# Graph layer and routed experts on one core: transposing tile loads, the table and the last join cut into pieces, and whole-tile operations from tile 16

## The chip, the cores and the metric

The kernel runs on one core of one Trainium2 chip. The metric is the device time of a run in microseconds. The kernel before took 677.31 us in the median of three runs (674.11 to 677.7).

## What is computed

`x` is 16 batches of 512 rows of 128 numbers. The reference adds two residual branches to it.

```
x = x + gnn(layernorm(x))            # 8 Euler steps with a 512x512 matrix, folded into matrix powers
x = x + ffn(layernorm(x)):
    probs = softmax(flat @ router_w.T)            # 8192 tokens, 8 experts
    the two best experts per token, gates scaled to sum 1
    y = w2[e] @ (silu(w1[e] @ t) * (w3[e] @ t))   # hidden size 341, for the chosen two
    out = sum of gate * y
```

## The kernel before, in words

**First part, to about 332 us.** Four groups (`NG`) of four batches go through `body(g, tail)`, which also finishes the group ahead of it: `s2` with its two products, the layer norm of the second branch, the router and `place`, which gives each token two rows in a DRAM buffer `slots`. POOL (GpSimd) writes there by index, in 32 scatters a group (`scatter`, L444, 128 rows each, one for each column of 128 tokens and each of the two choices), which `group_moves` and `scatters` cut into 16 pieces of two. A row of `slots` is 137 words: the high and low fp16 halves of 128 numbers, the row of the result, and eight gates.

**Tile loop, about 340 to 635 us.** Each expert has a region in `slots`, and 71 tiles (`NTILES`) of 256 rows (`SLOT`) cover them. A small table `tabi` (first row and expert of each tile) is worked out on VectorE in three parts (`table_counts`, `table_places`, `table_copy`) as soon as two, three and four groups have been placed. The parts cover tiles 0 to 23, 24 to 39 and 40 to 70. `load_tiles` on SyncE loads a tile (L374) into a ring of eight places, once the result of eight tiles back has been written out. Tiles from 24 on wait for all scatters of group 2, tiles from 40 on for all of group 3.

For each tile:
- TensorE, `early`: four transposes (L1493) to PSUM, then the load of the tile's expert number into a register (L1495). ScalarE copies the result to `XT` (`xt`, L676).
- TensorE, `front`: three thirds (`HC`) of the hidden size, each with six matmuls of 256 columns (L1535 to L1537) into one PSUM bank: three for `w1`, three for `w3`.
- For each third ScalarE's silu (L704), VectorE's product (`whole`, L1219), ScalarE's high half (L522) and VectorE's low half (`lo`, L1224).
- TensorE, `back`: 18 matmuls of 128 columns (L1260 to L1262).
- ScalarE, `y_out` (L720): twice 128 columns times the gate into a ring of four places `Y`. It waits until the tile four back has been put.
- POOL, `put_tile` (L504): two indirect DMAs to `ybuf`.

`tiles_loop` writes this order for ScalarE, VectorE and TensorE: in `step(t)` `early(t + 2)`, `front(t + 1)`, `back(t)`. The first 16 tiles are written out, and ahead of each stands `between(t)`, in which the rest of group 3's work is cut up: its norm (ScalarE `ln2_norm`, `ln2_hi` for chunks 2 and 3 at tiles 0 and 1), router (tiles 2 to 4), choices (`first_choice` and `second_choice`, tiles 4 and 5), `gates` (6), `place` (8) and the table's second and third part (9 to 15). The norm's scale comes from POOL (`ln2_rstd`, L466 and L468), where it stands between the scatters of group 2. POOL starts with the puts after all 32 scatters of group 2, and from tile 9 (`first_move`) it adds the 32 scatters of group 3, two to each of two out of three tiles.

**The end, to 675 us.** Once everything is put, `ybuf` is loaded in eight blocks, added in pairs and to `X`, and stored.

## Time and profile before

| what | value |
|---|---|
| median of three runs | 677.31 us |
| the profiled execution | 677.22 us, its span 675.4 us |
| mean granted TensorE clock in it | 0.947 of full speed |
| busy share of PE, DVE, ACT, POOL | 85%, 62%, 58%, 48% |
| matmuls | 4953, 426 from each of lines 1535 to 1537 |
| POOL's indirect DMAs | 142 puts (mean 974 ns), 128 scatters (mean 1010 ns) |

How to read it: the busy share of PE counts modelled ends of pipelined matmuls, so that a busy PE need not be at its peak. A row of the timeline gives start, duration, engine, line and what is done; in brackets stands how long the engine was idle before it and what ended that. "issue" is idle time for which the profile shows nothing that was waited for. Times of start count from the start of the span.

### The profile page before, as it was taken

The page shows a single profiled execution, that of the slowest core. Times are in us where ns is not written, and L with a number is a line of the kernel's source. Part 1 is how long each engine was busy: PE and PEld are TensorE (multiplying, and loading weights), DVE is VectorE, ACT ScalarE, POOL GpSimd, SP SyncE. Part 2 cuts the span into 40 slices and gives each one's busy share as a digit, 9 for nine tenths or more (in the row PEclk, how much of TensorE's full clock was granted, in tenths as well). Part 3 has the DMA queues.
Part 4 walks back from the last instruction along what each step waited for, and adds up shares of the span by engine and source line. Part 5 has one row for each costly group of instructions (what it writes and reads, how often), then busy time and mean ns, then how long its engine had stood idle before and what let it go on. Part 6 is the DMA issues. An engine that isn't in the chain of part 4 may idle for free.

```text
span 675.4 us, 15691 instructions
## 1 busy us (share of the span) xinstructions
PE 570.8 (85%) x4953; PEld 389.4 (58%) x4954; DVE 420.6 (62%) x1386; ACT 389.7 (58%) x1042; POOL 321.7 (48%) x365
## 2 busy tenths in 40 slices
PE   4988889999999999999875889996998999999300
PEld 1545535545544554555434778885977889899200
DVE  4966554575757666575864479762655676666264
ACT  2443544457533743376107987884877898899200
POOL 2100010031074755567377746777777765556400
PEclk9999989999999999999996989997999999999755
DMA  7522400000010010101041222244333333322398
GB/s 225 169 103 84 142 1 1 1 0 1 2 51 18 34 34 30 39 18 43 25 118 42 57 73 72 85 122 116 85 86 85 103 99 84 81 80 57 125 366 287
DMA packets 34190, 54.76 MB, mean 81 GB/s; under 512 B 7061, under 2 KB 24853, under 8 KB 32714
## 3 DMA queue, kind: packets, MB, share of 16 engines
q1 hardware_dynamic: 25498, 35.79, 18.0%
q0 software_dynamic: 8640, 18.30, 8.2%
q8 instruction: 29, 0.48, 0.3%
q14 instruction: 23, 0.19, 0.1%
HBM read 31.59 MB, written 24.58 MB: 83 GB/s over the span
## 4 chain that ended last, share of the span: by engine, by line
PE 47%; DVE 14%; POOL 13%; ACT 11%; DMA 7%; issue 6%; SPq 1%; ACTq 0%; POOLq 0%; DVEq 0%
PE ps L1260 11%; PE ps L1261 11%; PE ps L1262 11%; POOL slots L444 7%; POOL ybuf L504 5%; PE ps L1535 4%; PE ps L1537 4%; PE ps L1536 4%; ACT XR L522 2%; ACT xn L532 2%; DMA B<-ybuf 1%; DMA Z<-ybuf 1%; PE ps L1493 1%; DMA ybuf<-xn,B 1%; DVE Z L833 1%
## 5 line engine op out<-in xcount | busy, mean ns | idle before, releaser
L504 POOL DMA_INDIRECT ybuf<-xn,B x142 | 138.2, 974 | 74.1 <-ACT xn L720 42.4
L444 POOL DMA_INDIRECT slots<-pay,idx x128 | 129.3, 1010 | 73.2 <-DVE idx L1015 36.2
L1219 DVE SCALAR_TENSOR_TENSOR stage<-ps,stage 128x256 f32<-128x256 f32 x213 | 86.0, 423 | 84.6 <-ACT stage L704 82.0
L1535 PE MATMUL ps<-XT,W 128*128 128x256 f16 x426 | 119.4, 280 | 11.0 <-DVE stage L1219 7.3
L1537 PE MATMUL ps<-XT,W 128*128 128x256 f16 x426 | 119.1, 280 | 0.0
L1536 PE MATMUL ps<-XT,W 128*128 128x256 f16 x426 | 119.0, 279 | 0.0
L704 ACT ACTIVATE stage<-ps 128x256 f32<-128x256 f32 x213 | 78.4, 390 | 22.9 <-PE ps L1537 20.9
L433 POOL TENSOR_TENSOR rstd<-var,mhalf 128x4 f32<-128x4 f32 x18 | 21.4, 1192 | 136.6 <-DVE var L748 136.4
L1260 PE MATMUL ps<-W,B 128*128 x426 | 78.0, 222 | 2.9 <-ACT xn L720 1.8
L522 ACT ACTIVATE B<-stage 128x256 f16<-128x256 f32 (+1 forms) x214 | 75.2, 416 | 5.9 <-DVE stage L1219 5.6
L1261 PE MATMUL ps<-W,B 128*128 x426 | 77.7, 222 | 0.0
L1262 PE MATMUL ps<-W,B 128*128 x426 | 77.3, 221 | 0.0
L1224 DVE TENSOR_TENSOR B<-stage,B 128x256 f16<-128x256 f32 x213 | 77.1, 417 | 0.0
L522 ACT ACTIVATE Z<-ps 128x128 f16<-128x128 f32 (+1 forms) x128 | 28.4, 274 | 72.0 <-PE ps L1262 71.6
L522 ACT ACTIVATE XT<-ps 128x512 f16<-128x512 f16 (+1 forms) x87 | 58.7, 675 | 5.9 <-PE ps L1493 5.9
L1535 PEld LDWEIGHTS ps<-XT,W 128*128 x426 | 42.4, 100 | 22.6 <-issue 16.4
L1260 PE MATMUL ps<-B,Xh 128*128 128x512 f16 x128 | 48.5, 379 | 2.8 <-DVE B L818 2.8
L720 ACT ACTIVATE xn<-ps,B 128x128 f32<-128x128 f32 x142 | 43.5, 358 | 10.3 <-DMA ybuf<-xn,B 7.8
L1262 PE MATMUL ps<-B,Xh 128*128 128x512 f16 x128 | 48.5, 379 | 0.0
L1261 PE MATMUL ps<-B,Xh 128*128 128x512 f16 x128 | 48.5, 379 | 0.0
L582 ACT ACTIVATE xn<-X,shift,rstd 128x128 f32<-128x128 f32 x64 | 26.3, 483 | 38.5 <-POOL shift L468 38.5
L899 DVE SCALAR_TENSOR_TENSOR X<-ps,X 128x128 f32<-128x128 f32 x64 | 19.1, 298 | 47.3 <-ACT Z L522 47.3
(221 smaller groups left out, 1310.8 us busy)
## 6 DMA issues: line engine op xcount, KB each, us to landing
B<-slots SPq DMA_DIRECT2D x71, 137.0 KB, 2.3
Z<-ybuf SPq DMA_DIRECT2D x4, 1024.0 KB, 8.9
out_rows<-X SPq DMA_DIRECT2D x8, 512.0 KB, 5.8
stage<-in_w_t SPq DMA_DIRECT2D x2, 1364.0 KB
ybuf<-xn,B POOLq DMA_INDIRECT x142
slots<-pay,idx POOLq DMA_INDIRECT x128, 2.4
U<-ybuf SPq DMA_DIRECT2D x2, 1024.0 KB, 8.8
B<-ybuf SPq DMA_DIRECT2D x2, 1024.0 KB, 10.1
```

What stands on the lines that cost most here:

```text
L444: nc.gpsimd.indirect_dma_start(out=slots, out_offset=bass.IndirectOffsetOnAxis(ap=places[:, k, tt:tt + 1], axis=0), in_=rows[:, tt, :], in ...
L504: nc.gpsimd.indirect_dma_start(out=ybuf, out_offset=bass.IndirectOffsetOnAxis(ap=XS[:, u, a, D:D + 1], axis=0), in_=Y[:, u % NY, a, :], in ...
L522: copy = lambda o, i, sc=1.0: nc.scalar.activation(o, i, ACT.Copy, scale=sc)
L704: nc.scalar.activation(sil[:, q, c], ps[:, c, 0:SLOT], ACT.Silu, scale=p2(-SW)).then_inc(s(f"sil{c}"), 1)
L1219: v.scalar_tensor_tensor(hf[:, q, c], ps[:, c, SLOT:2 * SLOT], p2(-SW), sil[:, q, c], ALU.mult, ALU.mult).then_inc(s(f"h_whole{c}"), 1)
L1224: return v.tensor_tensor(Hh[:, q, 1, c], hf[:, q, c], Hh[:, q, 0, c], ALU.subtract)
L1260: mm(out_ap, lhs(0), rhs(0), start=first, stop=False)
L1261: mm(out_ap, lhs(0), rhs(1), start=False, stop=False)
L1262: return mm(out_ap, lhs(1), rhs(0), start=False, stop=last)
L1535: mm(o, hi, XTf[:, q, 0], start=True, stop=False)
L1536: mm(o, hi, XTf[:, q, 1], start=False, stop=False)
L1537: ins = mm(o, lo, XTf[:, q, 0], start=False, stop=True)
```

## The change

1. **Tile loads.** The load of a tile becomes two DMAs on SyncE: a transposing one for the 256 fp16 numbers of each row (`dma_start_transpose` to `XTf`, now a ring of eight), and a plain one for the other nine words (`REST`). The transposes of TensorE and the copy of ScalarE (`xt`) are gone. The transposing load waits until `front` of eight tiles back is done (`h_done2`), the plain one as before. SyncE waits for `v_done` before the first. The expert's register is loaded in `early`, now without transposes.
2. **The table's first part and the join.** `table_counts(0)`, `table_places(0)`, `table(0)` and `table_copy(0)` go into the last `body`. `front(0)` comes right after the first product of `s2`; the four chunks of the second product (`s2(NG - 1, True, (t,))`), of `x2_chunk` and of group 3's norm go into `between` of tiles 0 to 5. On POOL the last eight pieces of group 2's scatters and the four `ln2_rstd` go between the puts of tiles 0 to 3. Router, choices, gates and `place` of group 3 move three tiles later (to 5 to 11), and `first_move` from 9 to 12. The second and third part of the table stay at tiles 9 to 15.
3. **From tile 16.** `front(t)` writes to one of two sets of three PSUM banks (`banks`). Silu, product, high and low half are one operation each for the whole tile, with 768 columns. The loop's step is `front(t + 2)`, `back(t)`, `late(t + 2)` (ScalarE's high half), `early(t + 3)`.

```diff
@@ load_tiles (SyncE)
+                        sp.wait_ge(s("h_done2"), t - UNROLL + 1)
+                    sp.dma_start_transpose(XTf[:, u], slots.bitcast(F16)[bass.ds(r, SLOT), 0:2 * D]).then_inc(s(f"xt{u}"), 16)
+                    if t >= UNROLL:
                         sp.wait_ge(s(f"put{u % NY}"), 32 * ((t - UNROLL) // NY + 1))
-                    sp.dma_start(XS[:, u], slots[bass.ds(r, SLOT), :].rearrange("(p a) w -> p a w", a=2)).then_inc(s(f"xs{u}"), 16)
+                    sp.dma_start(XS[:, u], slots[bass.ds(r, SLOT), D:].rearrange("(a p) w -> p a w", a=2)).then_inc(s(f"xs{u}"), 16)
@@ POOL
-            for q in range(NC):
-                ln2_rstd(NG - 1, q)
-                group_moves(NG - 2, 8 + 2 * q, 10 + 2 * q)
-            first_move = 9
+            first_move = 12
             for t in range(NTILES):
+                if t < NC:
+                    ln2_rstd(NG - 1, t)
+                    group_moves(NG - 2, 8 + 2 * t, 10 + 2 * t)
                 if t == first_move:
@@ tiles_loop
+            for t in range(WIDE):
+                between(t)
+                if t + 2 <= WIDE:
+                    early(t + 2, (t + 2) % UNROLL)
+                if t + 1 < WIDE:
+                    front(t + 1, (t + 1) % UNROLL)
+                if t + 2 >= WIDE:
+                    early(t + 3, (t + 3) % UNROLL)
+                    front(t + 2, (t + 2) % UNROLL)
+                back(t, t % UNROLL)
+                if t + 2 >= WIDE:
+                    late(t + 2, (t + 2) % UNROLL)
             def step(t, u):
-                    early(t + 2, (u + 2) % UNROLL)
-                if not isinstance(t, int) or t + 1 < NTILES:
-                    front(t + 1, (u + 1) % UNROLL)
+                    front(t + 2, (u + 2) % UNROLL)
                 back(t, u)
+                    late(t + 2, (u + 2) % UNROLL)
+                    early(t + 3, (u + 3) % UNROLL)
@@ ScalarE: between, silu, late
-                if t < 2:
-                    ln2_norm(NG - 1, t + 2)
-                    ln2_hi(NG - 1, t + 2)
-                if t == 2:
+                if 1 <= t < 1 + NC:
+                    ln2_norm(NG - 1, t - 1)
+                    ln2_hi(NG - 1, t - 1)
+                if t == 5:
                     rt_evac(NG - 1, 0)
                     rt_evac(NG - 1, 1)
-                if t == 3:
+                if t == 7:
                     rt_evac(NG - 1, 2)
                     rt_evac(NG - 1, 3)
-                if t == 5:
+                if t == 8:
                     expo(NG - 1)
+                    act.wait_ge(s(f"h_done{HC - 1}"), t + 1)
+                    nc.scalar.activation(sil[:, q], banks(u)[:, :, 0:SLOT], ACT.Silu, scale=p2(-SW)).then_inc(s("sil"), 1)
+            def hidden_hi(t, u):
+                act.wait_ge(s("h_whole"), wide_count(t))
+                copy(Hh[:, u % 2, 0], hf[:, u % 2]).then_inc(s("h_hi"), 1)
@@ VectorE: between
-                if t == 4:
+                if t == 7:
                     first_choice(NG - 1)
-                if t == 5:
+                if t == 8:
                     second_choice(NG - 1)
-                if t == 6:
+                if t == 9:
                     gates(NG - 1)
-                if t == 8:
+                if t == 11:
                     place(NG - 1)
@@ TensorE: between
-                if t == 3:
-                    pe.wait_ge(s("table"), 1)
+                if t == 6:
                     logits(NG - 1, 0)
                     logits(NG - 1, 1)
+                if t == 7:
                     rt(NG - 1, 2)
                     rt(NG - 1, 3)
-                if t == 4:
+                if t == 8:
                     logits(NG - 1, 2)
                     logits(NG - 1, 3)
```

Lines in the rows below are those of each kernel's own file; 26 to 37 lines lie between the same statement in the two.

**POOL, around the last scatters of group 2 (L444, in the change L474).** The second column names what is written and read; L504 (L530) is a put. Before:

```order
L466 TENSOR_TENSOR rstd<-var,mhalf 128x4 [waits var2]
L468 TENSOR_TENSOR shift<-negm,rstd 128x4 [waits pow2]
L452 TENSOR_TENSOR pay<-pay,one 128x4 [waits moved2_3]
L444 DMA slots<-pay,idx 69376x137 [waits second_rows]
L444 DMA slots<-pay,idx 69376x137 x3
L504 DMA ybuf<-xn,B 20224x128 [waits y_ready]
L504 DMA ybuf<-xn,B 20224x128
```

With the change:

```order
L474 DMA slots<-pay,idx 69376x137 x3
L530 DMA ybuf<-xn,B 20224x128 [waits y_ready]
L530 DMA ybuf<-xn,B 20224x128
L496 TENSOR_TENSOR rstd<-var,mhalf 128x4 [waits var2]
L498 TENSOR_TENSOR shift<-negm,rstd 128x4 [waits pow2]
L482 TENSOR_TENSOR pay<-pay,one 128x4 [waits moved2_3]
L474 DMA slots<-pay,idx 69376x137 [waits second_rows]
L474 DMA slots<-pay,idx 69376x137 x3
```

The two puts of tile 2 now stand ahead of the last norm's scale, and so do those of tiles 0 and 1.

**SyncE, at the load of tile 40.** Before:

```order
L374 ISA [waits put3]
L374 DMA B<-slots 128x274
L371 TENSOR_LOAD stage [waits moved3_3,moved3_2,pad_st,moved3_1,dummy_st,moved3_0,table]
L371 ISA x2
L374 ISA [waits put0]
L374 DMA B<-slots 128x274
```

With the change:

```order
L403 ISA [waits put3]
L403 DMA B<-slots 128x2x9
L397 TENSOR_LOAD stage [waits moved3_3,moved3_2,pad_st,moved3_1,dummy_st,moved3_0,table]
L397 ISA x2
L400 ISA [waits h_done2]
L400 DMA_TRANSPOSE B<-slots 128x2x256
L403 ISA [waits put0]
L403 DMA B<-slots 128x2x9
```

The wait for group 3's scatters stays where it was; each tile has two issues and two waits in place of one.

**TensorE, from the end of `back` to the next `front`, in the loop from tile 16.** Before (the transposes are L1493):

```order
L1262 MATMUL ps<-W,B 128x128
L1493 MATMUL ps<-k,B 128x128 [waits fx_ready,xs2]
L1493 MATMUL ps<-k,B 128x128 x3
L1495 TENSOR_LOAD stage
L1535 ISA [waits h_whole0,fx_ready]
```

With the change:

```order
L1299 MATMUL ps<-W,B 128x128
L1521 ISA
L1521 TENSOR_LOAD stage
L1557 REGISTER_ALU [waits xt1]
L1565 ISA [waits h_whole]
```

The transposes are gone. The register that is loaded is now that of the `front` that follows at once; before it was that of the one after.

## Rows read from the trace of the kernel before

**Rows 1.** Windows: each engine's busy us (instructions), clock, DMA share, GB/s.

```profile
280.00:332.00 52.00, 48.58 (x332) 26.34 (x330) 33.96 (x151) 26.57 (x69) 28.57 (x36) 1.00 0.09 28
332.00:388.00 56.00, 41.98 (x361) 27.66 (x359) 29.67 (x110) 29.81 (x70) 43.96 (x50) 0.88 0.25 70
...
414.00:513.00 99.00, 89.46 (x1026) 78.37 (x1026) 61.10 (x181) 75.88 (x231) 76.12 (x80) 0.97 0.35 96
...
545.00:635.00 90.00, 84.78 (x1040) 77.29 (x1038) 58.42 (x156) 76.55 (x234) 53.37 (x56) 0.99 0.27 76
```

**Rows 2.** Timeline of POOL: start, us, engine, line, what, idle before.

```profile
373.16 1.04 POOL L466 TENSOR_TENSOR rstd<-var,mhalf 128x4 f32<-128x4 f32 x1
...
380.17 0.96 POOL L504 DMA_INDIRECT ybuf<-xn,B  x1 [0.30 <-issue]
...
414.05 0.96 POOL L444 DMA_INDIRECT slots<-pay,idx  x1 [0.31 <-issue]
...
512.41 0.96 POOL L444 DMA_INDIRECT slots<-pay,idx  x1 [0.30 <-issue]
...
544.77 0.95 POOL L504 DMA_INDIRECT ybuf<-xn,B  x1 [0.48 <-ACT xn L720]
...
633.93 0.96 POOL L504 DMA_INDIRECT ybuf<-xn,B  x1 [0.30 <-issue]
```

**Rows 3.** Waits between 388 and 414 us: total, times, longest.

```profile
POOL ybuf L504 <- ACT xn L720: 12.7, 6, 4.0
```

**Rows 4.** Timeline of ScalarE, 374 to 422 us.

```profile
374.52 1.65 ACT L582 ACTIVATE xn<-X,shift,rstd 128x128 f32<-128x128 f32 x4 [1.58 <-POOL shift L468]
...
379.06 0.61 ACT L720 ACTIVATE xn<-ps,B 128x128 f32<-128x128 f32 x2
...
383.72 0.61 ACT L720 ACTIVATE xn<-ps,B 128x128 f32<-128x128 f32 x2
...
388.39 0.61 ACT L720 ACTIVATE xn<-ps,B 128x128 f32<-128x128 f32 x2
...
392.09 0.61 ACT L720 ACTIVATE xn<-ps,B 128x128 f32<-128x128 f32 x2
...
410.63 0.61 ACT L720 ACTIVATE xn<-ps,B 128x128 f32<-128x128 f32 x2
...
418.19 0.61 ACT L720 ACTIVATE xn<-ps,B 128x128 f32<-128x128 f32 x2
...
421.03 0.61 ACT L720 ACTIVATE xn<-ps,B 128x128 f32<-128x128 f32 x2
```

**Rows 5.** Timeline of TensorE over one tile.

```profile
569.90 0.39 PE L1493 MATMUL ps<-k,B 128*128 128x128 f16 x4
570.17 0.28 PE L1535 MATMUL ps<-XT,W 128*128 128x256 f16 x1
...
572.14 0.22 PE L1260 MATMUL ps<-W,B 128*128 x1
...
573.15 0.39 PE L1493 MATMUL ps<-k,B 128*128 128x128 f16 x4
```

**Rows 6.** Groups by line and shape, 545 to 632 us: busy, mean ns, idle.

```profile
L1219 DVE SCALAR_TENSOR_TENSOR stage<-ps,stage 128x256 f32<-128x256 f32 x78 | 32.4, 424 | 26.9 <-ACT stage L704 26.4
L704 ACT ACTIVATE stage<-ps 128x256 f32<-128x256 f32 x78 | 30.0, 387 | 8.9 <-PE ps L1537 8.0
...
L522 ACT ACTIVATE XT<-ps 128x512 f16<-128x512 f16 x24 | 14.4, 600 | 0.0
```

**Rows 7.** DMA issues, page: count, KB each, median us to landing.

```profile
B<-slots SPq DMA_DIRECT2D x71, 137.0 KB, 2.3
...
slots<-pay,idx POOLq DMA_INDIRECT x128, 2.4
```

**Rows 8.** Instructions of line 374, first eight: ns min/median/max, first and last start.

```profile
L374 SPq DMA_DIRECT2D B<-slots x8: 332/333/379, 342.6 to 351.1; - x8
```

**Rows 9.** Instructions of line 1495: ns min/median/max, first and last start.

```profile
L1495 PEldq TENSOR_LOAD <-stage x71: 296/303/493, 344.8 to 622.2; - x71
```

More of the change, by code:

```diff
@@ L708, in hidden_hi, with silu @@
-            def hidden_hi(t, q, cs):
-                for c in cs:
-                    act.wait_ge(s(f"h_whole{c}"), t + 1)
-                    copy(Hh[:, q, 0, c], hf[:, q, c]).then_inc(s(f"h_hi{c}"), 1)
+            def silu(t, u):
+                q = u % 2
+                if narrow(t):
+                    for c in range(HC):
+                        act.wait_ge(s(f"h_done{c}"), t + 1)
+                        nc.scalar.activation(sil[:, q, c], ps[:, c, 0:SLOT], ACT.Silu,
+                                             scale=p2(-SW)).then_inc(s(f"sil{c}"), 1)
+                    for c in range(HC):
+                        act.wait_ge(s(f"h_whole{c}"), t + 1)
+                        copy(Hh[:, q, 0, c], hf[:, q, c]).then_inc(s(f"h_hi{c}"), 1)
+                else:
+                    act.wait_ge(s(f"h_done{HC - 1}"), t + 1)
+                    nc.scalar.activation(sil[:, q], banks(u)[:, :, 0:SLOT], ACT.Silu, scale=p2(-SW)).then_inc(s("sil"), 1)
@@ L1212, in between, with hidden @@
                     table_copy(2)
-            def hidden(t, q):
+            def hidden(t, u):
+                q = u % 2
                 def whole(c):
@@ L1364, in zz, with s2 @@
                     ins.then_inc(s("z_done"), 1)
-            def s2(g, second, last=lambda: None):
+            def s2(g, second, chunks=range(NC)):
                 shared = not (isinstance(g, int) and g == NG - 1)
@@ L1373, in s2 @@
                     pe.wait_ge(s("z_split"), NC * GB * (g + 1))
-                for i in range(NC):
-                    if i == NC - 1:
-                        last()
+                for i in chunks:
                     if second:
@@ L1420, in prefix, with table @@
                 mm(psR[:, 2 * P:3 * P], ones16, m, start=True, stop=True).then_inc(s("prefix"), 1)
+            def table(part):
+                n = STARTS[part + 1] - STARTS[part]
+                pe.wait_ge(s("tab_rows"), part + 1)
+                if part > 0:
+                    pe.wait_ge(s("table"), part)
+                    pe.wait_ge(s("route"), NG + 1)
+                for c in range(COLS):
+                    ins = mm(psR[0:1, 3 * P + c * n:3 * P + (c + 1) * n], rows_t[0:n, c:c + 1], ident32[0:n, 0:n], start=True, stop=True)
+                ins.then_inc(s("tab_psum"), 1)
             def body(g, tail):
@@ L1450, in body @@
                         logits(g - 1, 3)
+                    if g == NG - 1 and j == 1:
+                        table(0)
                     if j and (tail or j > 1):
@@ L1552, in back @@
                 ins.then_inc(s("y_done"), 1)
+            pe.wait_ge(s("table"), 1)
+            early(0, 0)
+            early(1, 1)
+            front(0, 0)
             tiles_loop(pe, early, front, back, between)
```

153 lines of the change are left out of this document (70 added, 83 removed).

## The prediction

> **What bounds the kernel now.** I read the page's slices first, to split the span, and then the windows of the tile loop with POOL's and ScalarE's timelines beside them. Four stretches show.
>
> *332 to 388 us.* POOL issues group 2's scatters without a break and then the first puts; tile 0's put starts at 380.17 [rows 2]. ScalarE waits for POOL's last norm scale and starts that norm at 374.52 [rows 4]. TensorE's granted clock is 0.88 on the mean, so part of the stretch runs at 1.2 GHz [rows 1].
>
> *388 to 414 us.* POOL waits 12.7 us for `y_out` [rows 3]. The chain of TensorE, ScalarE and VectorE with the routing of group 3 in it is the slow one here.
>
> *414 to 545 us.* POOL is the bound. In 99 us it is busy 76.12 over 80 instructions, and with 0.30 of issue time ahead of each that is 100 us [rows 1, 2]. From the first scatter of group 3 (414.05) to the last (512.41) it needs 98.4 us. It stays behind until tile 43, whose put at 544.77 is the first again to wait for ScalarE.
>
> *545 to 635 us.* TensorE is the bound. From tile 43's first put to tile 70's second (633.93) lie 27 periods and one issue of 1.26, so a period is (89.16 - 1.26) / 27 = 3.256 us [rows 2]. One tile in detail: transposes 0.27, front 1.97, back 1.01 [rows 5]. POOL's own need is 2 x 1.26 = 2.53 a tile. After the last put (ends 634.9) follows a tail of 40.5 us that the change doesn't touch.
>
> **The change, part by part.** Edits that I cost at nothing: the table's first part moves ahead of the join. It is about 3.6 us of small VectorE work, and in 280 to 332 us VectorE is busy 33.96 of 52 [rows 1]. TensorE, with 48.58 of 52, is the fuller one. If that cover isn't there, up to 3.6 us come on top.
>
> *Period of the last stretch.* Without transposes TensorE saves 0.22 to 0.27 a tile [rows 5]; I take 0.24, which gives 3.02. Whole-tile operations must stay beneath that. A narrow one takes 0.39 (silu) or 0.42 us (product), and the copy of 512 columns 0.60 [rows 6]. So one of 768 costs more than 0.60 and less than three narrow ones (1.2); I take 0.85. ScalarE then has two of them and y_out (0.61 [rows 4]), 2.3 us a tile, and VectorE 1.8. Both hide under 3.02. The chain silu, product, high, low of one tile is about 3.5 us, but two fronts and two backs (6 us) lie between its ends. Only at the very end is it bare, as before.
>
> *The start of group 3's scatters.* It depends on POOL, then on ScalarE, then on the routing chain. POOL now has three pairs of puts (7.6 us) ahead of the last norm scale. The norm starts at 374.5 + 7.6 = 382.1. From a norm's start to the y_out behind it were 4.54 us (379.06 - 374.52 [rows 4]); the XT copy, some 0.5, goes, so y_out of tile 4 starts at 386.1. From there I add up what each tile cost before [rows 4]:
> - Tile 5, with two XR copies: 4.67 (388.39 - 383.72) less 0.5, to 390.3.
> - Tile 6, plain: 2.84 (421.03 - 418.19), to 393.1.
> - Tile 7, with XR copies and the first choice: 4.2, and a new wait. VectorE asks for the logits a tile earlier than TensorE makes them, so that front and back (2.98) stand before them, and hidden work queues behind the choice (tile 4 cost 3.70 before, 0.86 over a plain one). Between 0.9 and 3.8; I take 3.4, since all of front and back really is ahead. To 400.7.
> - Tiles 8 to 11 with second choice, gates, prefix, place, and the table's second part, which used to come behind: (410.63 - 392.09) + (418.19 - 410.63) less two plain tiles (5.68) makes 20.42, less 0.5 for one copy that was in the way. To 420.6.
> - y_out 0.6 and the pair of puts 2.5: scatters start at **423.7**, against 414.05.
>
> POOL's floor for that moment is put 0's old start and twelve pairs, 380.17 + 30.3 = 410.5. It binds if the chain costs nothing; that is the early end. The late end is the clock, below.
>
> *The gate at tile 40.* From the first to the last scatter POOL has the same 32 scatters and 22 pairs of puts: 423.7 + 98.4 = 522.1. A scatter lands 2.4 us after its issue [rows 7]: 524.5. SyncE then needs about 0.9 to read the table and issue (its pace is 8.5 / 7 = 1.21 a load [rows 8], less the 0.34 of the issue): 525.4. A plain load lands in 2.3 [rows 7]. For a transposing one no row exists; not below 2.3, since it moves nearly the same bytes, and I take 3.3 and bound it by twice a plain one, 4.6. So 528.7. Before, that gate was invisible, since tile 40 also waited for put 32. Now front(40) stands ahead of back(38). Front 2.0, back 1.0, 0.2 to start: y_out(38) at 531.9, and that is where TensorE becomes the bound.
>
> *Sum.* Thirty periods of 3.02 to y_out(68): 622.5, done 623.1. Then three pairs of puts, 7.6: 630.7, against 634.9 before. That is -4.2 us. From it I take back 2.0 for the clock: TensorE idles in 350 to 385 us much as before, and each front at 1.2 GHz costs 2 us more; one of those that count, I think, falls there. Net -2.2, so 677.2 - 2.2 = **675.0 us**. The profiled execution (677.22) stands 0.1 below the median shown. The shorter period is worth 30 x 0.24 = 7.1 us; scatters that start 10 us later, and the gate behind them, take most of it back.
>
> **A rule against the change.** In the last stretch four transposes cost TensorE 0.27 us a tile [rows 5]. The Trainium skill, page "VectorE: DVE Perf modes", section "The three transpose paths", prices a 128x128 transpose at 390 ns on TensorE and at 1309 ns by DMA, and its rules for kernel authors prefer TensorE if PSUM will do. As an estimate from that page, four one after the other are 5.24 us a tile, and the sum would come to 622.5 + 30 x 2.22 = 689 for y_out(68), 67 us later. The page "Advanced Engine Details and Errata", section "X-Bar Transpose (TRN2)", says instead that such DMAs are as fast as plain ones. No row here shows either; the first rival below is the one that the price of the first page would bring about.
>
> **Rivals.**
> - *Loads become the bound* (slower). SyncE and its queue must deliver a tile every 3.02 us from tile 40 on. Two plain loads would be 2.42. If the transposing one alone costs two and a half plain ones (3.0), the pair takes 4.2, and 30 tiles cost 35 us: 710. It decides above 3.02 a tile. For it: one more issue and wait, in order behind each other. Against: plain loads leave much room, and DMA share is 0.27 [rows 1].
> - *The join really is shorter* (faster). If first choice needs no extra wait and the small work hides, the scatters start near POOL's floor, 13 us earlier: 662. For it: POOL is idle some 13 us of that stretch, so there is something to gain. Against: VectorE's order is fixed, and each tile's product queues behind the routing.
> - *The clock stays low* (slower). If TensorE runs at 1.2 GHz through tiles 5 to 8, front and back take 3 us more each tile; with three of them on the chain that is 9, of which 2 are in my sum: 682.
> - *The register load is bare* (slower). It takes 0.30 [rows 9] and now stands right before the front that uses it. If TensorE's sequencer isn't ahead, 31 x 0.30 = 9.3: 684.
> - *The period does not shrink* because something else holds it at 3.256: 30 x 0.236 = 7.1: 682.
>
> **Chances.** About 0.5% (3.4 us) is what a measurement of this kernel can tell from no change. My sum 0.50, of which 0.17 beyond the bound on the fast side, 0.31 within and 0.02 slower, since a scatter start off by 3 us moves it so far. Shorter join 0.20 (0.18 faster, 0.02 within). Loads 0.10 slower. Clock 0.12 (0.09 slower, 0.03 within). Register 0.05 slower. Period 0.03 (0.02 within, 0.01 slower). Together faster 0.35, same 0.38, slower 0.27. The range leaves out the load rival and the last of the shorter join: 664 to 686.
>
> **What would show it.** The first scatter of group 3 near 424 us and the last near 522; TensorE's wait for the load of tile 40 just behind it; POOL idle from about 392 to 424 in pieces; a period of 3.02 from tile 40 on; wide silu near 0.8 us. I am wrong if group 3's scatters start before 415, if SyncE issues tile pairs further apart than 3 us with no put to wait for, if TensorE idles in each tile of the loop, or if the last body ends later than 332 us.

## The result

The changed kernel takes 690.17 us in the median of four runs (685.93 to 690.48); the kernel before took 676.9 in four runs on the same chip (674.11 to 677.7). The ratio is 1.0189, 95% interval 1.0155 to 1.0223: slower by 1.9%. Forecast were 675.0 us and a range to 686. The profiled execution took 690.48 us, its span is 688.7, its mean granted clock 0.927 of full speed.

The windows of the changed kernel (span's time, each engine's busy us and instructions, clock, DMA share, GB/s) answer to [rows 1]:

```profile
280.00:336.00 56.00, 51.04 (x346) 27.65 (x345) 37.38 (x164) 27.46 (x73) 30.71 (x38) 1.00 0.12 33
336.00:390.00 54.00, 41.65 (x313) 27.96 (x312) 28.49 (x100) 27.44 (x72) 42.51 (x50) 0.91 0.33 72
...
426.00:533.00 107.00, 88.49 (x922) 73.97 (x922) 51.38 (x73) 58.29 (x115) 81.14 (x81) 0.94 0.39 87
533.00:546.00 13.00, 7.66 (x54) 6.37 (x55) 2.08 (x3) 2.17 (x4) 8.27 (x9) 0.57 0.42 89
546.00:648.00 102.00, 95.68 (x1101) 84.35 (x1098) 58.23 (x61) 69.33 (x124) 68.83 (x66) 0.98 0.36 79
```

The fourth line is new. TensorE is busy 7.66 of 13 us there, at a mean clock of 0.57, in a stretch where it was never idle before.

POOL's timeline of the changed kernel (L474 is a scatter, L530 a put) answers to [rows 2]:

```profile
426.30 0.96 POOL L474 DMA_INDIRECT slots<-pay,idx  x1 [0.30 <-issue]
...
460.18 1.64 POOL L530 DMA_INDIRECT ybuf<-xn,B  x1 [0.30 <-issue]
462.12 0.96 POOL L474 DMA_INDIRECT slots<-pay,idx  x1 [0.30 <-issue]
463.39 1.65 POOL L474 DMA_INDIRECT slots<-pay,idx  x1 [0.30 <-issue]
...
531.66 0.96 POOL L474 DMA_INDIRECT slots<-pay,idx  x1 [0.30 <-issue]
...
545.32 0.96 POOL L530 DMA_INDIRECT ybuf<-xn,B  x1 [2.59 <-ACT xn L750]
...
560.90 0.96 POOL L530 DMA_INDIRECT ybuf<-xn,B  x1 [0.59 <-ACT xn L750]
...
647.96 0.95 POOL L530 DMA_INDIRECT ybuf<-xn,B  x1 [0.30 <-issue]
```

The reader sees three things. Group 3's first scatter is at 426.30, against 414.05 before and 423.7 in the forecast. From first to last scatter it takes 105.4 us instead of 98.4, and 12 of the 76 rows take 1.37 to 1.68 us, where before none took more than 1.19. And from tile 43's first put (560.90) to tile 70's second, 27 tiles need (87.06 - 1.26) / 27 = 3.178 us each, against 3.256 before and 3.02 forecast.

The gate at tile 40, on SyncE, TensorE and ScalarE of the changed kernel:

```profile
535.09 1.21 SPq L400 DMA_TRANSPOSE B<-slots  x1
536.51 0.41 SPq L403 DMA_DIRECT2D B<-slots  x1
537.75 1.21 SPq L400 DMA_TRANSPOSE B<-slots  x1
...
538.34 0.39 PE L1565 MATMUL ps<-B,W 128*128 128x256 f16 x1 [9.95 <-DMA B<-slots]
...
542.40 0.81 ACT L736 ACTIVATE stage<-ps 128x768 f32<-128x768 f32 x1 [9.46 <-PE ps L1567]
544.42 0.62 ACT L750 ACTIVATE xn<-ps,B 128x128 f32<-128x128 f32 x2 [1.21 <-PE ps L1299]
```

The last scatter is issued at 531.66, the transposing load of tile 40 at 535.09, and its landing starts `front(40)` at 538.34. That is 6.7 us behind the scatter, as forecast (6.6). But TensorE had been idle for 9.95 us, and its granted clock stood at 1.2 GHz (0.50 from 533 to 542 us). `front(40)` and `back(38)` took 6.1 us to `y_out(38)` at 544.42, where the forecast had 3.2.

The new whole-tile operations and their cost between 548 and 646 us, by line and form (busy, mean ns, idle before), as [rows 6] had the narrow ones:

```profile
L1266 DVE TENSOR_TENSOR B<-stage,B 128x768 f16<-128x768 f32 x30 | 28.7, 958 | 27.3 <-ACT B L551 20.0 <-issue 7.3
L1263 DVE SCALAR_TENSOR_TENSOR stage<-ps,stage 128x768 f32<-128x768 f32 x30 | 28.7, 957 | 11.2 <-ACT stage L736 10.5 <-issue 0.7
L551 ACT ACTIVATE B<-stage 128x768 f16<-128x768 f32 x30 | 25.3, 843 | 2.3
L736 ACT ACTIVATE stage<-ps 128x768 f32<-128x768 f32 x29 | 23.5, 810 | 15.1 <-PE ps L1567 15.1
```

L736 is silu, L1263 the product, L551 the high half, L1266 the low half: 0.81 to 0.96 us, where the forecast took 0.85 for each. As work they are covered.

### The profile page after: what moved, and what is told of

Same layout as the page of the kernel before. It is cut to its first block, busy times and chain, and to the rows that moved or that the text cites. A ratio compares the mean times of both kernels' runs of the same rounds, so it can differ in the third digit from the quotient of the medians.

```text
span 688.7 us, 14729 instructions
## 1 busy us (share of the span) xinstructions
PE 567.9 (82%) x4669; PEld 378.7 (55%) x4670; DVE 400.8 (58%) x1163; ACT 342.6 (50%) x751; POOL 331.8 (48%) x365
## 4 chain that ended last, share of the span: by engine, by line
PE 45%; DVE 15%; POOL 13%; ACT 9%; DMA 8%; issue 6%; SPq 2%; DVEq 0%; POOLq 0%; ACTq 0%
PE ps L1297 11%; PE ps L1299 10%; PE ps L1298 10%; POOL slots L474 7%; POOL ybuf L530 5%; PE ps L1565 5%; PE ps L1567 4%; PE ps L1566 4%; ACT XR L551 2%; ACT xn L561 1%; DMA B<-ybuf 1%; DMA Z<-ybuf 1%; DMA stage<-in_w_t 1%; DMA ybuf<-xn,B 1%; DVE Z L864 1%
## 5 line engine op out<-in xcount | busy, mean ns | idle before, releaser
L530 POOL DMA_INDIRECT ybuf<-xn,B x142 | 146.7, 1033 | 74.1 <-ACT xn L750 43.6
L474 POOL DMA_INDIRECT slots<-pay,idx x128 | 130.7, 1021 | 73.0 <-DVE idx L1046 36.0
L1565 PE MATMUL ps<-B,W 128*128 128x256 f16 x426 | 122.1, 287 | 37.9 <-DVE stage L1248 19.6
L1566 PE MATMUL ps<-B,W 128*128 128x256 f16 x426 | 121.7, 286 | 0.0
L1567 PE MATMUL ps<-B,W 128*128 128x256 f16 x426 | 121.6, 285 | 0.0
L1266 DVE TENSOR_TENSOR B<-stage,B 128x768 f16<-128x768 f32 x55 | 52.7, 959 | 71.6 <-ACT B L551 64.3
L1297 PE MATMUL ps<-W,B 128*128 x426 | 80.3, 225 | 9.2 <-ACT xn L750 9.1
L1298 PE MATMUL ps<-W,B 128*128 x426 | 79.9, 225 | 0.0
L1299 PE MATMUL ps<-W,B 128*128 x426 | 79.6, 224 | 0.0
L1565 PEld LDWEIGHTS ps<-B,W 128*128 x426 | 43.4, 102 | 54.1 <-issue 46.9
L1263 DVE SCALAR_TENSOR_TENSOR stage<-ps,stage 128x768 f32<-128x768 f32 x55 | 52.6, 956 | 32.8 <-ACT stage L736 30.9
L551 ACT ACTIVATE B<-stage 128x768 f16<-128x768 f32 (+2 forms) x104 | 65.4, 656 | 12.5 <-DVE stage L1248 9.2
L551 ACT ACTIVATE Z<-ps 128x128 f16<-128x128 f32 (+1 forms) x128 | 28.4, 274 | 73.8 <-PE ps L1299 73.4
L736 ACT ACTIVATE stage<-ps 128x768 f32<-128x768 f32 x55 | 44.6, 810 | 39.5 <-PE ps L1567 39.3
L1297 PE MATMUL ps<-B,Xh 128*128 128x512 f16 x128 | 49.0, 383 | 1.1 <-DVE B L849 1.1
L1297 PEld LDWEIGHTS ps<-W,B 128*128 128x128 f16 x426 | 42.9, 101 | 12.6 <-issue 11.4
L1299 PE MATMUL ps<-B,Xh 128*128 128x512 f16 x128 | 49.3, 385 | 0.0
L1298 PE MATMUL ps<-B,Xh 128*128 128x512 f16 x128 | 49.2, 384 | 0.0
L1567 PEld LDWEIGHTS ps<-B,W 128*128 x426 | 43.7, 102 | 7.4 <-issue 0.3
L1566 PEld LDWEIGHTS ps<-B,W 128*128 x426 | 43.7, 102 | 5.9
```

The lines of the kernel that those rows point to most:

```text
L474: nc.gpsimd.indirect_dma_start(out=slots, out_offset=bass.IndirectOffsetOnAxis(ap=places[:, k, tt:tt + 1], axis=0), in_=rows[:, tt, :], in ...
L530: nc.gpsimd.indirect_dma_start(out=ybuf, out_offset=bass.IndirectOffsetOnAxis(ap=XS[:, u, a, 0:1], axis=0), in_=Y[:, u % NY, a, :], in_off ...
L551: copy = lambda o, i, sc=1.0: nc.scalar.activation(o, i, ACT.Copy, scale=sc)
L736: nc.scalar.activation(sil[:, q], banks(u)[:, :, 0:SLOT], ACT.Silu, scale=p2(-SW)).then_inc(s("sil"), 1)
L1263: v.scalar_tensor_tensor(hf[:, q], banks(u)[:, :, SLOT:2 * SLOT], p2(-SW), sil[:, q], ALU.mult, ALU.mult).then_inc(s("h_whole"), 1)
L1266: v.tensor_tensor(Hh[:, q, 1], hf[:, q], Hh[:, q, 0], ALU.subtract).then_inc(s("h_parts"), 1)
```

## The experiments

Each kernel was compared with the kernel before on the same chip. "Three parts" are those of the section on the change: 1 loads, 2 table and join, 3 whole-tile operations. "Period" is the mean from one front's first matmul to the next between 560 and 624 us, "step" that from the last matmul of `back` to the first of the next front; both are worked out from the timelines of TensorE; before, the step holds the four transposes. "Scatters" is the first and last of group 3. The kernels ran on different chips, on which the kernel before took 675.03 to 677.06 us in the median.

| kernel | what it is | median us | ratio (95% interval) | scatters | period, step |
|---|---|---|---|---|---|
| before | | 676.9 | 1 | 414.1, 512.4 | 3.29, 0.36 |
| after | parts 1, 2, 3 | 690.17 | 1.0189 (1.0155 to 1.0223) | 426.3, 531.7 | 3.21, 0.28 |
| e_loads | part 1 | 671.12 | 0.9925 (0.9898 to 0.9952) | 414.7, 512.9 | 3.19, 0.26 |
| e_nojoin | parts 1, 3 | 674.59 | 0.9961 (0.9939 to 0.9984) | 413.2, 515.8 | 3.15, 0.23 |
| e_narrow | parts 1, 2 | 676.57 | 0.9999 (0.9977 to 1.002) | 427.3, 525.0 | 3.19, 0.27 |
| e_dense | after, scatters in each tile | 679.0 | 1.004 (1.0 to 1.008) | 425.9, 508.0 | 3.16, 0.25 |
| e_last | e_dense, last piece at tile 34 | 686.7 | 1.0154 (1.0115 to 1.0193) | 426.2, 529.5 | 3.23, 0.30 |
| e_low3 | after, low half in three | 684.14 | 1.0144 (1.0097 to 1.0192) | 422.5, 522.5 | 3.20, 0.27 |
| e_prod3 | after, product in three | 690.26 | 1.0202 (1.0172 to 1.0232) | 426.4, 530.9 | 3.22, 0.29 |
| e_fix | e_dense and e_low3 | 675.4 | 0.9993 (0.9969 to 1.0017) | 427.6, 506.9 | 3.18, 0.28 |
| e_reg | after, register a tile earlier | 687.59 | 1.017 (1.0125 to 1.0215) | 425.4, 531.1 | 3.23, 0.31 |
| e_reg2 | after, register inside front | 686.63 | 1.0141 (1.0118 to 1.0164) | 423.1, 528.7 | 3.16, 0.07 |
| e_addr | after, no register load | 682.44 | 1.0126 (1.0089 to 1.0163) | 425.5, 529.5 | 2.97, 0.06 |
| e_static | after, no load, fixed addresses | 680.9 | 1.0058 (1.0033 to 1.0083) | 424.2, 529.7 | 2.97, 0.06 |
| e_table | after, table's first part back | 693.57 | 1.0237 (1.0194 to 1.028) | 430.9, 536.6 | 3.21, 0.29 |
| e_best1 | part 1, dense, register in front | 673.45 | 0.9939 (0.9921 to 0.9957) | 414.1, 493.8 | 3.15, 0.06 |
| e_best2 | e_nojoin, low half in three | 669.14 | 0.9915 (0.9884 to 0.9946) | 411.9, 509.8 | 3.20, 0.27 |

### The parts by themselves

**e_loads**: the kernel before with part 1. The diff is that of the change for `load_tiles`, `early` without transposes, `front` reading `XTf[:, u]` and waiting for `xt{u}`.

> The kernel before with the transposing loads alone (part 1 of the change). Theory: period of the last stretch 3.02 instead of 3.256, scatters where they were (414 to 512), tile 40's load lands near 520, long before front(40); 30 x 0.236 = 7 off: 670. Rival 1 (a register load without transposes beside it costs 0.13 a tile): 674. Rival 2 (many small packets of the transposing loads slow POOL's DMAs or the loads themselves): 677 or more, with POOL rows longer than 0.96 us.

Measured: 671.12, 0.75% faster than before. The scatters stood as before, TensorE did not idle near tile 40, the rows on POOL were short (the second put of a tile took 0.97 us on the mean). The period was 3.19, not 3.02, so rival 1 has the better of it in the period; the time lies nearer to the theory's 670 than to its 674.

**e_nojoin**: e_loads and part 3 (`tiles_loop`, `banks`, the wide silu, product, high and low half of the changed kernel).

> The kernel before with parts 1 and 3 (transposing loads and whole-tile operations from tile 16), without part 2: table and join as before. Theory: first scatter of group 3 near 414.5, first to last 103 (long rows on POOL beside the wide operations), last near 518, tile 40's load lands near 525, ahead of its front, so no idle TensorE there; period 3.2; 672 to 675 us, so that part 2 is worth about 15 of the changed kernel's 690. Rival (the wide operations cost as much as the join): 680.

Measured: 674.59, first to last scatter 102.6, as the theory had it, and TensorE did not wait for tile 40's load. Part 3 alone costs 0.36% on top of part 1; the two intervals overlap, so that this step rests on the scatters more than on the time.

**e_narrow**: the changed kernel with narrow operations and backs one tile behind throughout.

```diff
         def narrow(t):
-            return isinstance(t, int) and t < WIDE
+            return True
@@ tiles_loop, step
-                    front(t + 2, (u + 2) % UNROLL)
+                    early(t + 2, (u + 2) % UNROLL)
+                if not isinstance(t, int) or t + 1 < NTILES:
+                    front(t + 1, (u + 1) % UNROLL)
                 back(t, u)
...
```

> The changed kernel without part 3: every tile with three narrow operations and backs one tile behind, as before; transposing loads and the rearranged join stay. Theory (the join costs about 10 us at the first scatter of group 3, the wide operations 4 to 5 us among the scatters and the tighter gate some more): first scatter 422 to 426, first to last 98 to 99, last near 522 to 524, 680 to 682 us. Rival (part 3 costs nothing but rows on POOL that are covered): as changed, 688 to 690.

Measured: 676.57, better than the theory's 680 to 682, with the scatters where it had them (427.3, 97.7 us to the last). Part 2 costs 0.74% on top of part 1. A piece of it is already the wait at tile 40: with the last scatter at 525.0, TensorE stood 3.94 us for that load.

So parts 1, 2 and 3 measured alone add up to 1 - 0.0075 + 0.0074 + 0.0036 = 1.0035. All together are at 1.0189. The missing 1.5%, 10 us, are in no part alone.

### The gate at tile 40

**e_dense**: POOL takes a piece of group 3's scatters in each of tiles 12 to 27.

```diff
-                if first_move <= t < first_move + 2 * len(moves16) and (t - first_move) % 3 < 2:
-                    n = (t - first_move) // 3 * 2 + (t - first_move) % 3
+                if first_move <= t < first_move + len(moves16):
+                    n = t - first_move
```

> The changed kernel with group 3's 16 pieces of scatters in each of tiles 12 to 27 instead of two tiles out of three. Theory (the gate at tile 40 sets the last stretch): the last scatter is issued 15 pairs of puts after the first, near 508 us instead of 531.7, tile 40's load lands near 515, TensorE's idle 9.95 us before front(40) is gone, and from tile 31 on TensorE sets the pace; 676 to 680 us against 690. Rival (POOL's backlog sets it, the same scatters and puts lie ahead of tile 38 in either order): only the 2.6 us that POOL waited at 545.3 go, 687.5.

Measured: 679.0, with the last scatter at 508.00, within the theory's 676 to 680. In the window in which the changed kernel's TensorE stood still it now works, at full clock:

```profile
533.00:546.00 13.00, 12.63 (x151) 11.23 (x149) 7.78 (x9) 9.17 (x17) 10.26 (x10) 1.00 0.41 89
```

This kernel changed two things, the gate and what POOL does between 426 and 530 us.

**e_last** puts only the gate back:

```diff
-                if first_move <= t < first_move + len(moves16):
-                    n = t - first_move
+                if first_move <= t < first_move + len(moves16) - 1 or t == 34:
+                    n = min(t - first_move, len(moves16) - 1)
```

> e_dense with one thing put back: its sixteenth piece of scatters (two of 32) stands at tile 34, where the changed kernel has it, and the other fifteen stay in tiles 12 to 26. Theory (the gate at tile 40 is the cost): the last scatter is issued near 528 us, tile 40's load lands near 535, TensorE idles some 8 us before front(40) again, 686 us against 679 of e_dense. Rival (the sparse order costs the time, by what POOL does between 426 and 530, and the gate is only where it shows): 679 to 680.

Measured: 686.7, the last scatter at 529.52. POOL, timeline of e_last:

```profile
529.52 0.96 POOL L474 DMA_INDIRECT slots<-pay,idx  x1 [0.31 <-issue]
530.79 1.52 POOL L530 DMA_INDIRECT ybuf<-xn,B  x1 [0.30 <-issue]
...
542.84 0.96 POOL L530 DMA_INDIRECT ybuf<-xn,B  x1 [1.10 <-ACT xn L750]
```

Two scatters of 32, issued late, cost 7.7 us of median. TensorE stood still for 4.1 us here, not the 8 that I had written. What it did next ran at 1.2 GHz:

```profile
535.00:540.00 5.00, 3.98 (x20) 2.87 (x21) 0.00 (x0) 0.00 (x0) 3.78 (x5) 0.50 0.45 89
```

From `y_out(37)` to `y_out(38)` passed 9.9 us (532.03 to 541.94), in e_dense 3.2 (531.00 to 534.16). The time came out as forecast, and the rival (679 to 680) is refuted: the gate, with the low clock behind it, is the cost.

### The rows on POOL

**e_low3**: the low half of a tile in three operations again.

```diff
-                    v.tensor_tensor(Hh[:, q, 1], hf[:, q], Hh[:, q, 0], ALU.subtract).then_inc(s("h_parts"), 1)
+                    for c in range(HC):
+                        ins = v.tensor_tensor(Hh[:, q, 1, c], hf[:, q, c], Hh[:, q, 0, c], ALU.subtract)
+                    ins.then_inc(s("h_parts"), 1)
```

> The changed kernel with VectorE's low half as three operations of 256 columns instead of one of 768. Theory (POOL's indirect DMAs are held while VectorE's wide operation with two SBUF inputs runs): the second put of a tile in the last stretch falls from 1.23 us to near 0.96 or 1.05, the rows of 1.4 to 1.65 us among the scatters shrink, and the stretch from first to last scatter loses about 4 of its 105.4 us; 686 us. Rival (the rows are long for another reason, such as the transposing loads): rows, stretch and time as in the changed kernel, 690.

**e_prod3**: the product in three operations, the low half in one.

```diff
-                    v.scalar_tensor_tensor(hf[:, q], banks(u)[:, :, SLOT:2 * SLOT], p2(-SW), sil[:, q],
-                                           ALU.mult, ALU.mult).then_inc(s("h_whole"), 1)
+                    for c in range(HC):
+                        ins = v.scalar_tensor_tensor(hf[:, q, c], banks(u)[:, c, SLOT:2 * SLOT], p2(-SW), sil[:, q, c],
+                                                     ALU.mult, ALU.mult)
+                    ins.then_inc(s("h_whole"), 1)
```

> The changed kernel with the product (silu times second half, one input in PSUM) as three operations of 256 columns, and the low half in one of 768. Theory (what holds POOL's DMAs is the wide operation with two inputs in SBUF, the low half): rows on POOL stay as in the changed kernel, second put 1.19 us on the mean, first to last scatter 105; 690. Rival (any wide VectorE operation holds POOL): rows fall like in e_low3, 686.

Measured: e_low3 684.14, 100.0 us between first and last scatter; e_prod3 690.26, 104.5 us. The puts from 546 to 640 us in groups by line (busy, mean ns, idle), first of e_low3, then of e_prod3:

```profile
L530 POOL DMA_INDIRECT ybuf<-xn,B x60 | 59.5, 991 | 34.7 <-ACT xn L750 25.3 <-issue 9.4
```

```profile
L530 POOL DMA_INDIRECT ybuf<-xn,B x60 | 68.5, 1141 | 27.3 <-ACT xn L750 18.1 <-issue 9.1
```

In the changed kernel the mean was 1076 ns. Only the low half matters: both its inputs lie in SBUF, while the product has one in PSUM. VectorE of the changed kernel beside the POOL rows shown above:

```profile
460.03 0.96 DVE L1266 TENSOR_TENSOR B<-stage,B 128x768 f16<-128x768 f32 x1 [0.91 <-ACT B L551]
461.38 0.96 DVE L1263 SCALAR_TENSOR_TENSOR stage<-ps,stage 128x768 f32<-128x768 f32 x1 [0.39 <-issue]
463.24 0.96 DVE L1266 TENSOR_TENSOR B<-stage,B 128x768 f16<-128x768 f32 x1 [0.91 <-ACT B L551]
```

The DMAs that start at 460.18 and 463.39, each 0.15 us after the start of a wide low half, take 1.64 and 1.65; the one at 462.12, begun within a product, takes 0.96. The Trainium skill, page "Advanced Engine Details and Errata", section "GPSIMD Details", says that the pool engine shares a read and a write interface with VectorE and conflicts with its instructions that have two inputs in SBUF. The trace and the two runs agree: 1076 ns fell to 991 without the wide low half, and did not fall without the wide product.

That it rose to 1141 there has a reason which the rows give too. First a low half and the second put begun within it in the changed kernel, then the same pair in e_prod3:

```profile
574.28 0.96 DVE L1266 TENSOR_TENSOR B<-stage,B 128x768 f16<-128x768 f32 x1 [0.91 <-ACT B L551]
574.84 1.23 POOL L530 DMA_INDIRECT ybuf<-xn,B  x1 [0.30 <-issue]
```

```profile
572.96 0.96 DVE L1268 TENSOR_TENSOR B<-stage,B 128x768 f16<-128x768 f32 x1 [0.91 <-ACT B L551]
573.39 1.36 POOL L530 DMA_INDIRECT ybuf<-xn,B  x1 [0.30 <-issue]
```

Both puts end 1.79 us after the low half began. So it is throughout the tile loop of the changed kernel from 440 us on: a DMA that starts 0.13 to 0.80 us into a wide low half ends 1.78 to 1.82 us after the low half's start, some 0.84 after its end, and of the 90 that start elsewhere none takes more than 0.98. How long a row becomes is set by how early in the subtraction it starts, 0.56 us into it in the one kernel and 0.43 in the other.

In time alone e_low3 isn't clear of the changed kernel, since the intervals overlap; the rows and the stretch carry the argument.

**e_best2**: the same edit as e_low3, made to e_nojoin.

> e_nojoin (transposing loads and whole-tile operations, table and join as before) with the low half in three operations. Theory (the 3.5 us between e_nojoin and e_loads are the long rows on POOL): first to last scatter 98 to 99 instead of 102.6, 670 to 671 us. Rival (something else of the whole-tile pipeline costs them): 674.

Measured: 669.14, first to last scatter 97.9. The theory had 670 to 671, the rival 674. The long rows are what part 3 costs by itself, and this kernel is 0.85% faster than before; with 0.9915 against 0.9925 of e_loads, nothing of part 3 is left to pay.

**e_fix**: both repairs in the changed kernel.

> The changed kernel with both repairs: group 3's scatters in each of tiles 12 to 27, and the low half in three operations. Theory (the two costs are separate: 11 us of the gate, 4 to 6 of the rows on POOL): long rows shrink in the 82 us between first and last scatter too, but there they only amount to 3.6 us, and afterwards TensorE sets the pace; 676 to 677. Rival (they add fully): 673. Rival 2 (the rows are covered once the gate is gone): 679.

Measured: 675.4, 0.9993 of before (0.9969 to 1.0017), between the theory (676 to 677) and rival 1 (673), 3.6 us below e_dense. The time doesn't decide between them, but `y_out` does: from tile 12 to tile 38 e_fix needs 104.9 us and e_dense 107.7, and from tile 38 to 68 the two have 3.21 and 3.17 a tile. So the rows were worth 2.8 us ahead of tile 38 and nothing behind it, as the theory had it.

### The period

**e_reg**: each register is loaded a tile earlier.

```diff
@@ tiles_loop, behind the first sixteen tiles
+            early(WIDE + 3, (WIDE + 3) % UNROLL)
@@ step
-                if not isinstance(t, int) or t + 3 < NTILES:
-                    early(t + 3, (u + 3) % UNROLL)
+                if not isinstance(t, int) or t + 4 < NTILES:
+                    early(t + 4, (u + 4) % UNROLL)
```

> The changed kernel with each expert register loaded one tile earlier (from tile 16), so that the front behind the load does not use it. Theory (the register load is bare when the next instruction needs it): the gap between back and the next front shrinks by 0.13 us, the period from 3.17 to 3.04, 30 tiles, -4 us: 686. Rival (the sequencer stops at the load wherever it stands): 690.

Measured: 687.59, period 3.23, step 0.31. The gap did not close. That the front behind the load uses the register is not the reason.

**e_reg2**: the load stands inside front.

```diff
@@ early (TensorE)
+                if isinstance(t, int) and t <= WIDE:
+                    load_expert(t, u)
@@ front (TensorE), for t from WIDE on
                     ins.then_inc(s(f"h_done{c}"), 1)
+                    if c == 0 and not (isinstance(t, int) and (t < WIDE or t + 1 >= NTILES)):
+                        load_expert(t + 1, (u + 1) % UNROLL)
```

> The changed kernel with each tile's expert register loaded inside the front of the tile before, behind its first third, instead of between back and front (tiles from 17 on). In e_reg the load only changed its tile and the gap stayed. Theory (TensorE's sequencer is about 0.5 us ahead of the array at the end of a back, and the 0.31 us load behind the back eats that lead; inside front a matmul takes 0.11 us and the lead grows again): the step from the last matmul of back to the first of front falls from a mean of 0.28 us to 0.1, the period from 3.21 to 3.03; 31 tiles, -5: 685. Rival (the register arithmetic and the semaphores there are the gap, not the load): less than 0.05 a tile, 689.

Measured: 686.63, step 0.07, but period 3.16. The gap went where the theory sent it, and came back elsewhere: from front's first matmul to back's took 1.96 to 2.27 us instead of 1.97, from back's first to the next front's 1.07 to 1.27. TensorE of e_reg2, within one back:

```profile
576.57 0.22 PE L1297 MATMUL ps<-W,B 128*128 x1
576.67 0.23 PE L1298 MATMUL ps<-W,B 128*128 x1
576.73 0.22 PE L1299 MATMUL ps<-W,B 128*128 x1
576.79 0.23 PE L1297 MATMUL ps<-W,B 128*128 x1
576.91 0.23 PE L1298 MATMUL ps<-W,B 128*128 x1
```

Starts are 0.10 and 0.12 apart where a register operation stands between them, and 0.06 elsewhere. In e_addr below, with the same register operations and no load, the same starts are 0.05 to 0.06 apart. So the sequencer is short of time over the whole tile.

**e_static** and **e_addr** take work from it:

```diff
@@ early (TensorE); e_static and e_addr
-                pe.reg_load(expert[u], tabi[0:1, 1, t:t + 1] if isinstance(t, int) else tabi[0:1, 1, bass.ds(t, 1)])
+                if isinstance(t, int) and t <= WIDE:
+                    pe.reg_load(expert[u], tabi[0:1, 1, t:t + 1])
@@ expert_at, new; front and back; e_static alone
+                return pe.snap(expert[u], min_val=0, max_val=E - 1) if isinstance(t, int) and t <= WIDE else 0
...
-                e = pe.snap(expert[u], min_val=0, max_val=E - 1)
+                e = expert_at(t, u)
```

> The changed kernel in which TensorE uses the weights of expert 0 for every tile from 17 on, at fixed addresses, with no register load and no address arithmetic there (left out: the choice of the expert on TensorE for those tiles). In e_reg2 the load was moved into front, the gap behind back went to 0.06 us, and back and front grew by the same amount, period 3.16. Theory (TensorE's sequencer needs about 3.1 to 3.2 us a tile and sets the period, not the array): without load and arithmetic the period is 1.97 + 1.00 and little more, 3.00 against 3.21; 31 x 0.2 = 6 us off, 684. Rival (semaphores or the array set it): 3.15 or more, 688 to 690.

> The changed kernel without TensorE's register load from tile 17 on; the weights' addresses are still worked out from a register, which keeps the expert of an earlier tile (left out: the right expert on TensorE for those tiles). e_static took both away and its period was 2.97 against 3.21. Theory A (the load of 0.31 us alone carries the sequencer over what the array needs): period 2.97 to 3.00, 683. Theory B (the address arithmetic, 18 register operations a tile, is the larger part): 3.10 or more, 687.

Measured: 680.9 and 682.44. Each of 20 periods of e_static between 560 and 624 us was 2.97, without the 0.4 us more that every eighth tile cost (there the loop turns); e_addr had 2.96 to 2.98. Theory A holds. Both kernels leave out the right expert on TensorE from tile 17 on, so they show where time goes and are no versions to use. One tile of e_static, from the last matmul of a back:

```profile
573.53 0.22 PE L1299 MATMUL ps<-W,B 128*128 128x128 f16 x1
573.59 0.27 PE L1570 MATMUL ps<-B,W 128*128 128x256 f16 x1
...
575.55 0.22 PE L1297 MATMUL ps<-W,B 128*128 128x128 f16 x1
...
576.56 0.27 PE L1570 MATMUL ps<-B,W 128*128 128x256 f16 x1
```

And the same places of the changed kernel, with the gap between 575.87 and 576.04:

```profile
574.92 0.22 PE L1297 MATMUL ps<-W,B 128*128 x1
...
575.87 0.22 PE L1299 MATMUL ps<-W,B 128*128 x1
576.04 0.28 PE L1565 MATMUL ps<-B,W 128*128 128x256 f16 x1
```

The array needs 2.97 us a tile. One register load, 0.30 to 0.33 us on the sequencer in the median, lifts that to 3.2.

### The table, and a version with all that seemed to gain

**e_table**: the 19 small operations of the table's first part behind the last body, as before.

```diff
-                    if g == NG - 1 and j == 0:
-                        table_counts(0, run[:])
-                        table_places(0)
-                    if g == NG - 1 and j == 1:
-                        table_copy(0)
@@ behind the bodies
+            table_counts(0, prev[:])
+            table_places(0)
             u_all(NG - 1)
+            table_copy(0)
```

> The changed kernel with the table's first part behind the last body again, as in the kernel before (counts and places behind the body, copy behind the first U). Theory: the 19 small VectorE operations cost the last body about 1.7 us, and with the first puts POOL has slack; 1 to 2 us less, 688.5. Rival 1 (they were covered, and the loads of the first tiles now come 12 us later): 690 or more. Rival 2 (they cost the whole 3.6 us, or 4 us as the profiles of before and after differ at group 2's scatters): 686.

Measured: 693.57 (687.74 to 697.46), not less than the changed kernel. Group 2's first scatter came 1.5 us earlier (334.36 against 335.83), which is what the small operations cost. But rival 1 holds: the loads of the first tiles started at 345 instead of 328 us, TensorE stood 6.3 us for tile 0's load, and group 3's first scatter came 4.6 us later than in the changed kernel.

**e_best1**: e_loads with pieces in each of tiles 9 to 24 and the load inside front.

> The kernel before with the transposing loads, group 3's pieces of scatters in each of tiles 9 to 24, and each expert register loaded inside the front of the tile before. Theory: first scatter 414.7, last 82 us later at 497, TensorE the bound from about tile 28, period 3.03 to 3.05; y_out of tile 70 near 619; 661 to 663 us, faster than both kernels. Rival (only the dense order gains, the register load does not): 666.

Measured: 673.45, 2.3 us worse than e_loads; neither theory nor rival. The last scatter was at 493.8, but TensorE is never kept from work by the gate in e_loads, so nothing was to be won there. The scatters now came ahead of the puts of tiles 9 to 24: `y_out(28)` started at 498.9 instead of 486.0, and from there TensorE ran at its 3.15 a tile while POOL had slack. And the period did not fall to 3.03.

## Why the prediction was wrong

The last put ends at 648.9 in place of 630.7, 18.2 us late. Of these 2.0 were in the forecast as the clock's allowance, and the tail is 0.7 shorter: 15.5, which is 690.5 against 675.0. By its own steps:

- **The start of group 3's scatters**: 423.7 forecast, 426.3 measured, 2.6 late. Group 2's first scatter already came 4.0 late (335.83 against 331.85), so the sum for the join itself held to 1.4 us. Two things make the 4.0. One is the table, forecast as costing nothing: among kernels with the granted clock of the changed one up to 120 us, those with the table's first part behind the last body began group 2 at 333.73 (e_nojoin) and 334.36 (e_table), 1.5 to 2.1 us earlier. The rest is the clock: e_low3 has the same program up to tile 16, and its group 2 began at 330.9. Window from 90 to 120 us, the changed kernel, then e_low3:

```profile
90.00:120.00 30.00, 26.25 (x133) 13.35 (x131) 15.82 (x52) 12.31 (x34) 3.15 (x4) 0.89 0.00 1
```

```profile
90.00:120.00 30.00, 26.57 (x147) 13.75 (x146) 16.41 (x55) 11.49 (x32) 3.15 (x4) 1.00 0.00 1
```

- **The stretch of the scatters** was the largest of the terms that failed: "the same 32 scatters and 22 pairs of puts", 98.4 us, against 105.4. I counted POOL's instructions and took their durations for fixed. They lengthened by 4.6 us beside the wide low half (that total over 0.96 a row, 7.3 against 2.7 before), and 2.4 more is a wait for `y_out`. e_low3, e_prod3 and e_best2 show the cause.
- **The gate at tile 40**: 6.6 us from last scatter to front were forecast and 6.7 measured; the 3.3 us of landing, bounded by 2.3 and 4.6, came out as 3.25. What failed is the step behind it, "Front 2.0, back 1.0, 0.2 to start". After 9.95 us of standstill front and back ran at 1.2 GHz and took 2.9 us more than forecast. I had charged 2.0 for the clock, for another place (350 to 385 us). More than the term, I missed its weight: e_dense and e_last show that the gate is worth 7.7 to 11 us, since everything that makes the last scatter late (the join's 12, the rows' 5) is paid in full there, while in the kernel before, with `front(40)` one tile ahead and the scatter at 512.4, none of it was. With the scatter at 515.8 two fronts ahead cost nothing either (e_nojoin), and with one front ahead but the scatter at 525.0 TensorE stood 3.94 us (e_narrow). How much of the 9.95 is the second front ahead was not measured by itself.
- **The period**: 3.02 forecast, 30 x 0.24 = 7.1 us to gain. Measured by the same rows, 3.178 against 3.256, 2.3 us over the thirty tiles; from `y_out(38)` at 544.42 to `y_out(68)` at 640.3 it was 3.20, 5.3 us more than forecast. The term was mis-sized: of 0.24 us a tile 0.08 came. The four transposes [rows 5] mostly filled time in which the sequencer loaded the register, as the 2.97 without the load shows. The rival of the bare load (chance 0.05, 9.3 us) named the right instruction and the wrong reason; e_reg refuted that the use right behind it matters, e_addr showed that the load sets the period.
- **Last tiles**: 0.4 us more than forecast. 2.6 + 7.0 + 2.9 + 5.3 + 0.4 come to the 18.2. One of the forecast's own signs of being wrong, a last body that ends later than 332 us, came true with the scatters of group 2.

Of the rivals, loads that become the bound did not occur: SyncE's pairs from tile 40 on start 2.55 to 2.66 us apart (`DMA_TRANSPOSE` at 535.09, 537.75, 540.36 and 542.91), below 3.02. The estimate of 5.24 us a tile from the Trainium skill's page "VectorE: DVE Perf Modes", section "The three transpose paths", isn't borne out by these 2.66 us. The Trainium skill's page "Advanced Engine Details and Errata", section "X-Bar Transpose (TRN2)", which has such DMAs as fast as plain ones, is nearer, though landing took 3.25 against 2.3 us [rows 7] and the issue 1.21 against 0.33 [rows 8]. The shorter join did not occur either: POOL waited 14.3 us for `y_out` between 400 and 426.

Right were the mechanism of the join with its sum, the gate's place and length, and the cover of the wide operations as work. Wrong was what surrounds them: a neighbour engine that stretches POOL's instructions, and an unseen limit behind TensorE's busy time.

## What to carry to other kernels

When a bound engine's instructions are counted, their duration is also a forecast: ask which neighbour's operations the change makes longer, and whether both of their inputs lie in SBUF. When work is taken off an engine, ask what else would fill the hole; here the array had gaps because of its sequencer, and taking transposes off it gave back a third of their time. And when a change moves a wait closer to work that depends on it, by making it end later or by asking for its result earlier, add up every delay ahead of that wait once more, since what had slack before is now paid in full: parts that cost 0.35% in sum cost 1.9% together, and moving two of 32 scatters was worth 7.7 us.

## What the hardware showed unexpectedly

- POOL's indirect DMA of 0.96 us took up to 1.68 when it started within a 128x768 VectorE subtraction with both inputs in SBUF: it ended 1.78 to 1.82 us after the subtraction's start, wherever in it it had begun (0.13 to 0.80 us in). Begun within a 128x768 product that reads PSUM it stayed at 0.98 or less, and with subtractions of 128x256 in e_low3 it was 0.95 to 1.22.
- A register load of 0.30 to 0.33 us on TensorE's sequencer sets the pace of 36 matmuls: 3.15 to 3.23 us a tile with it, between `back` and `front` or inside `front`, 2.97 without. The address arithmetic alone costs nothing (2.97 too).
- A transposing load of 256 rows of 256 fp16 numbers took 1.21 us to issue on SyncE, against 0.42 for the plain one behind it with nine words a row, and tile 40's had landed 3.25 us after its start (2.75 to 3.33 in the other kernels in which TensorE waited for it). Such loads raised the DMA engines' share without slowing POOL: between 414 and 513 us e_loads has a share of 0.44 and 75.86 us of POOL, before 0.35 and 76.12 [rows 1].
- Kernels whose program is the same up to tile 16 began group 2's scatters between 330.9 us (e_low3) and 336.2 (e_fix). The granted clock differs in their first 120 us: from 30 to 60 us it is 1.00 in e_low3 and 0.94 in e_fix, from 90 to 120 us 1.00 and 0.89.
